# Dense weight groups in pairs over four PSUM banks, with transforms in other banks and dense statistics earlier

**Trace summary.** One profiled execution on the slowest core, in us unless ns is written; L12 is line 12 of the kernel. 1 busy time (PEld: TensorE's weight loads), 2 busy tenths in 40 slices (PEclk: granted clock), 3 DMA queues, 4 the chain that ended last, 5 costly groups with the idle time before them and its releaser, 6 DMA issues.

```text
span 1315.3 us, 23482 instructions
## 1 busy us (share of the span) xinstructions
PE 1063.1 (81%) x9508; PEld 697.5 (53%) x9508; DVE 804.1 (61%) x1702; ACT 443.2 (34%) x1027; POOL 508.2 (39%) x542
## 2 busy tenths in 40 slices
PE   2759888899979999537877878779797797977877
PEld 1656555565436446434555555555555455555555
DVE  4799888955546488834545546455464555646543
ACT  1689888852002101522222222222222222222220
POOL 5060000002670000045556555565555655556562
PEclk9689888999989999757988989889898998989889
DMA  6052000001100001221111111111111111111111
GB/s 172 8 171 70 1 1 1 1 1 56 23 19 25 25 18 32 63 75 41 41 37 48 41 42 45 39 48 43 41 45 39 47 41 42 43 43 45 39 43 29
DMA packets 48801, 55.34 MB, mean 42 GB/s; under 512 B 15543, under 2 KB 39129, under 8 KB 48182
## 3 DMA queue, kind: packets, MB, share of 16 engines
q0 software_dynamic: 16240, 31.95, 9.4%
q1 hardware_dynamic: 32454, 21.87, 5.8%
HBM read 42.10 MB, written 8.49 MB: 38 GB/s over the span
## 4 chain that ended last, share of the span: by engine, by line
PE 54%; another core or an unknown queue 17%; DVE 12%; ACT 7%; issue 5%; SPq 2%; DMA 1%; DVEq 1%
PE ps L1537 18%; PE ps L1684 14%; PE ps L1678 11%; DVE arena L1107 7%; PE ps L1663 7%; ACT arena L972 5%; SPq L681 2%; PE ps L1526 2%; PE ps L1697 1%; PE ps L1484 1%; DMA dinv_col<-dinv_scratch 1%; DVE arena L1259 1%; PE ps L1514 1%; DVE work L1118 1%
## 5 line engine op out<-in xcount | busy, mean ns | idle before, releaser
L837 POOL DMA_INDIRECT arena<-x_scratch,arena x437 | 412.1, 943 | 352.1 <-PE ps L1663 177.0
L1537 PE MATMUL ps<-arena,u 125*128 125x480 fp8e5 (+1 forms) x1575 | 366.8, 358 | 9.4 <-issue 8.0
L972 ACT COPY arena<-ps 125x400 f32<-125x400 f32 x364 | 168.3, 519 | 546.1 <-PE ps L1678 301.6
L1684 PE MATMUL ps<-arena,u 125*128 125x448 f32 x650 | 312.3, 562 | 2.8 <-ACT arena L972 1.8
L1678 PE MATMUL ps<-dinv_all,u 64*128 64x100 bf16 x4368 | 148.1, 218 | 160.9 <-ACT arena L972 127.8
L1330 DVE TENSOR_TENSOR u<-ps,arena 128x512 bf16<-128x512 bf16 x182 | 76.9, 422 | 290.3 <-PE ps L1678 146.9
L1678 PEld LDWEIGHTS ps<-dinv_all,u 64*128 64x128 bf16 x4368 | 120.2, 101 | 249.8 <-DVE u L1330 153.9
L1663 PE MATMUL ps<-hT,arena 128*128 128x160 f32 x874 | 218.0, 345 | 3.8 <-issue 3.8
L1537 PEld LDWEIGHTS ps<-arena,u 125*128 125x128 bf16 x1575 | 153.8, 98 | 120.4 <-issue 15.8
L1663 PEld LDWEIGHTS ps<-hT,arena 128*128 128x128 f32 x874 | 159.1, 208 | 93.7 <-issue 79.1
L1107 DVE TENSOR_TENSOR arena<-arena 128x2048 bf16<-128x2048 bf16 (+2 forms) x158 | 190.1, 1262 | 17.7 <-PE ps L1526 14.6
(11 more groups left out here) (187 smaller groups left out, 707.0 us busy)
## 6 DMA issues: line engine op xcount, KB each, us to landing
arena<-x_scratch,arena POOLq DMA_INDIRECT x437
arena<-hT SPq DMA_DIRECT2D x2, 1562.5 KB, 7.1
edge_scratch<-arena SPq DMA_DIRECT2D x5, 403.0 KB, 5.1
arena<-in_x_dram SPq DMA_DIRECT2D x1, 1562.5 KB
dinv_all<-dinv_scratch SPq DMA_DIRECT2D x1, 1562.5 KB, 8.5
h_scratch<-hT SPq DMA_DIRECT2D x1, 1562.5 KB, 6.8
first_term_scratch<-arena SPq DMA_DIRECT2D x1, 1562.5 KB
arena<-first_term_scratch SPq DMA_DIRECT2D x1, 1562.5 KB
```

Source lines behind the costliest of these rows:

```text
L837: nc.gpsimd.indirect_dma_start(out=gat[:, j, :], out_offset=None, in_=x1_d, in_offset=bass.IndirectOffsetOnAxis(ap=idxg[:, j:j + 1], axis= ...
L972: nc.scalar.copy(o, ps[0:BLK, octet_bank(k, w), 0:4 * ND].rearrange("p (i m) -> p m i", i=4)).then_inc(s_se, 1)
L1537: return T.matmul(ps[:, agg_bank(l, c), 0:CW[c]], u[0:BLK, s, k, :], region[:, s, 0:CW[c]], start=(first and s == 0 and k == 0), stop=(end ...
L1684: last = T.matmul(ps[:, 5, 0:NB * DN].rearrange("p (b n) -> p b n", b=NB), xb[0:BLK, s, :], sD[half][0:BLK].rearrange("p (b v) n -> p b v ...
```

**Old kernel.**

| what | value |
|---|---|
| median of 3 runs | 1309.05 us (1308.47 to 1310.14) |
| profiled execution: its own time, its span | 1317.16 us, 1315.3 us |
| mean granted TensorE clock | 0.907 |
| busy: TensorE, weight load, VectorE, ScalarE, GpSimd | 81%, 53%, 61%, 34%, 39% |
| idle of TensorE ahead of group matmuls (line 1678), whole span | 160.9 us, 127.8 us of it until a ScalarE copy of line 972 |
| TensorE busy in 900 to 1000 us | 80.47 us |
| GpSimd busy in 900 to 1000 us | 58.00 us |
| VectorE, ScalarE busy in 900 to 1000 us | 55.83 us, 24.73 us |

**Computes.**

```python
x = _layernorm(x + _L0_gnn_ref(...))               # three GCN layers, concatenated, linear
# second layer, with E = 50000 edges:
W = jnp.einsum('rb,bio->rio', w_comp, bases)       # 4 bases -> 8 relations
msg = x[edge_src] * edge_norm[:, None]
agg = jax.ops.segment_sum(msg, edge_type * N + edge_dst, num_segments=R * N)
out = jnp.einsum('rni,rio->no', agg.reshape(R, N, -1), W)
x = _layernorm(x + out)
```

**Patch.** Groups are built two in a row, one pair in banks 2 and 3 and in 6 and 7; a group waits for the copies of the group two before it. `finish` writes to the last 128 columns of bank 0, whose accumulator is narrower as the lower part now ends after four batches instead of seven, and `finish_dense` writes to bank 5, between two uses of it for dense sums. They move to tiles 15 and 10. VectorE makes the dense statistics ahead of the operands of the seventh batch (q = 6), the early part of the lower sum (`ahead_of`) in q = 7, and the statistics of the chunk in q = 8. TensorE waits at tile 15 for the dense statistics.

```diff
-    KR = QA - (-23 * QD // TPB)
+    KR = QA - (-16 * QD // TPB)
...
-    SPLIT = (P * BT) * 7 // TPB - WBACK
-    HB = 7
+    SPLIT = (P * BT) * 4 // TPB - WBACK
+    LW = P * (4 * BT - 1) // TPB + WN
+    HB = 4
...
+        def turned(bank):
+
+            return ps[:, bank, 512 - D:512] if bank == 0 else ps[:, bank, 0:D]
...
-        OCTET_BANKS = ((6, 7), (2, 6), (7, 2))
+        OCTET_BANKS = ((2, 3), (6, 7))
 
         def octet_bank(k, w):
 
-            return (6, 2)[w] if k % QD == QD - 1 else OCTET_BANKS[k % QD % 3][w]
+            return OCTET_BANKS[k % 2][w]
...
# VectorE, chunk:
                     for q in range(TB):
                         if q == 0:
                             octet(c, QA)
+                            octet(c, QA + 1)
+                        if q == 6 and rank >= 1:
+                            if rank == 1:
+                                dve.wait_ge(s_x1r, 48)
+                            stats_dense(c - 1)
                         moving(c, q, rank == 0)
...
-                        for k in range(QA + 1, end):
+                        if q == 7 and rank >= 1:
+                            ahead_of(c, HB)
+                        for k in range(QA + 2, end, 2):
                             if STEP.index(k - QA) - 1 in range(BT * q, BT * q + BT):
-                                prepare(c, k)
-                                octet(c, k)
-                        if q == 8 and rank >= 1:
-                            ahead_of(c, HB)
-                            if rank == 1:
-                                dve.wait_ge(s_x1r, 48)
-                            stats_dense(c - 1)
+                                for m in (k, k + 1):
+                                    prepare(c, m)
+                                    octet(c, m)
                         if q == 7:
                             indices(c + 1, 0, following)
-                        if q == 9:
+                        if q == 8:
                             if rank >= 1:
                                 stats(c - 1)
...
# TensorE:
                 def octet(c, k):
 
                     pe.wait_ge(s_md, 2 * (c * QD + (k + 1)))
-                    if k >= 1:
-                        pe.wait_ge(s_se, c * (2 * QD) + 2 * k - 1)
+                    if k >= 2:
+                        pe.wait_ge(s_se, c * (2 * QD) + 2 * (k - 1))
...
                     octet(c, QA)
+                    octet(c, QA + 1)
...
                         if j == DJ:
                             pe.wait_ge(s_se, c * (2 * QD) + 2 * QD)
+                            if rank >= 1:
+                                pe.wait_ge(s_dv, c)
                         if j >= DJ:
                             dense(j - DJ, half)
                         if rank >= 1:
-                            if j == 18:
-                                if rank >= 2:
-                                    pe.wait_ge(s_fv, c - 1)
+                            if j == 10:
                                 finish_dense(c - 1)
-                            if j == 24:
+                            if j == 15:
                                 pe.wait_ge(s_af, c)
-                                pe.wait_ge(s_dv, c)
                                 finish(c - 1)
                         k = QA + STEP[j + 1]
-                        if STEP[j] < STEP[j + 1] < QD and k < end:
+                        if STEP[j] < STEP[j + 1] < QD and STEP[j + 1] % 2 == 0 and k < end:
                             octet(c, k)
+                            octet(c, k + 1)
```

More of the change, by code:

```diff
@@ L57, in build_program @@
     KC = QA - (-DLEFT * QD // TPB)
-    KR = QA - (-23 * QD // TPB)
+    KR = QA - (-16 * QD // TPB)
     NP3 = 3 * NB
     ND = NB * NBLK
-    assert NCHK == DH + 1 and DN == 8 * QD and KC < QD <= KR < QA + QD - 1 and PG <= 6
+    assert NCHK == DH + 1 and DN == 8 * QD and KC < QD <= KR < QA + QD - 1 and PG <= 6 and QA % 2 == 0 and QD % 2 == 0
     PADN = 4095
@@ L242, in build_program @@
         aggD = work[:, 2, 0:NB * DN].rearrange("p (b n) -> p b n", b=NB)
-        accN = [ps[:, k, 0:NB * P].rearrange("p (b n) -> p b n", b=NB) for k in range(3)]
+        accN = [ps[:, k, 0:NB * w].rearrange("p (b n) -> p b n", b=NB) for k, w in enumerate((LW, P, P))]
+        assert LO[HB * BT] >= SPLIT and P - SPLIT + SPILL <= P and NB * LW + D <= 512
+        def turned(bank):
+            return ps[:, bank, 512 - D:512] if bank == 0 else ps[:, bank, 0:D]
         bnst = carve(A_BN, UBT * 8, fp32, 4).rearrange("p (t s) -> p t s", t=UBT)
@@ L1339, in lower @@
                 def lower(c):
-                    V.memset(aggf[:, :, ABOVE:P], 0.0)
-                    V.tensor_tensor(aggf[:, :, 0:ABOVE], accN[0][:, :, AT:P], carry[:, :, 0:ABOVE], ALU.add).then_inc(s_low, 1)
+                    V.memset(aggf[:, :, LW - AT:P], 0.0)
+                    V.tensor_tensor(aggf[:, :, 0:LW - AT], accN[0][:, :, AT:LW], carry[:, :, 0:LW - AT], ALU.add).then_inc(s_low, 1)
                     dve.wait_ge(s_low, c + 1)
@@ L1355, in ahead_of, with stats @@
                     V.tensor_tensor(aggf[:, :, ABOVE:P], accN[0][:, :, 0:AT], aggf[:, :, ABOVE:P], ALU.add).then_inc(s_af, 1)
-                def stats(c, bank=3):
+                def stats(c, bank=0):
                     dve.wait_ge(s_fin, c + 1)
                     yv = ystage[:, 1, :]
-                    link(V.tensor_tensor(yv, ps[:, bank, 0:D], x1r[:, ds(c, 1), :].rearrange("p s d -> p (s d)"), ALU.add))
+                    link(V.tensor_tensor(yv, turned(bank), x1r[:, ds(c, 1), :].rearrange("p s d -> p (s d)"), ALU.add))
                     link(V.bn_stats(fst[:, 0:6], yv))
@@ L1364, in stats, with stats_dense @@
                     V.bn_aggr(fst[:, 6:8], fst[:, 0:6]).then_inc(s_fv, 1)
-                def stats_dense(h, bank=3):
+                def stats_dense(h, bank=5):
                     dve.wait_ge(s_df, h + 1)
                     yv = ystageD[0:DN, 1, :]
-                    link(V.tensor_tensor(yv, ps[0:DN, bank, 0:D], x1rD[0:DN, ds(h, 1), :].rearrange("p s d -> p (s d)"), ALU.add))
+                    link(V.tensor_tensor(yv, turned(bank)[0:DN], x1rD[0:DN, ds(h, 1), :].rearrange("p s d -> p (s d)"), ALU.add))
                     link(V.bn_stats(fstD[0:DN, 0:6], yv))
@@ L1452, in _ @@
                 stats_dense(DH - 1, 6)
-                stats(C - 1)
+                stats(C - 1, 3)
                 norm_dense(DH - 1, False)
@@ L1687, in dense, with finish, finish_dense @@
                         last.then_inc(s_dp, 1)
-                def finish(c, bank=3):
+                def finish(c, bank=0):
                     for b in range(NB):
-                        last = T.matmul(ps[:, bank, 0:D], aggf[:, b, :], basesS[:, b, :], start=(b == 0), stop=(b == NB - 1))
+                        last = T.matmul(turned(bank), aggf[:, b, :], basesS[:, b, :], start=(b == 0), stop=(b == NB - 1))
                     last.then_inc(s_fin, 1)
-                def finish_dense(h, bank=3):
+                def finish_dense(h, bank=5):
                     pe.wait_ge(s_da, h + 1)
                     for b in range(NB):
-                        last = T.matmul(ps[0:DN, bank, 0:D], aggD[:, b, :], basesS[:, b, :], start=(b == 0), stop=(b == NB - 1))
+                        last = T.matmul(turned(bank)[0:DN], aggD[:, b, :], basesS[:, b, :], start=(b == 0), stop=(b == NB - 1))
                     last.then_inc(s_df, 1)
@@ L1756, in _ @@
                         pe.wait_ge(s_dv, DH - 1)
-                        finish(C - 1)
+                        finish(C - 1, 3)
                 pe.wait_ge(s_af, C + 1)
```

**Outcome.** New time over old: 1.0614, so slower.

The changed kernel takes 1388.84 us (median of 10 runs, 1384.23 to 1399.02) against 1308.85 us for the kernel before in the same session: a ratio of 1.0614, 95% interval 1.0576 to 1.0652. It is slower by 80 us; 1244 us had been forecast.

The account below looks back on a forecast made before the run. TensorE was taken to set the pace from about 560 us on; per chunk 9.7 - 1 - 3.6 = 5 us saved, times 13 is 65 us, so 1309 becomes 1244 us, within 1210 to 1285.

Parts of the forecast that it names:

- the wait for the copy was a wait for a bank: Ahead of group matmuls: TensorE idles 9.7 us per chunk until a ScalarE copy; pairs in four banks should remove most.
- VectorE hears of a group about 2.1 us after its start: Between pairs: VectorE starts about 2.1 us after the pair's first group, builds two in 2.4 us: 4.5 us, 1 us waiting left.
- the new wait at tile 15 costs 3.6 us per chunk: Transform moved to tile 15: VectorE makes its input behind other work, so TensorE stands some 3.6 us per chunk.
- The forecast wait for the dense statistics: At tile 15: one of two new waits, named with that for the transform's input in the strongest way to a slower kernel.
- the sum: Per chunk: 9.7 us of copy wait, less 1 and 3.6 us of waits, nets 5 us; 65 us over 13 chunks.
- The other side: At tile 15: two new waits bind VectorE and TensorE, losing over 10 us per chunk, about 1320 us; slower had chance 0.08.

**Why the prediction was wrong.**

The change was forecast to be 65 us faster (1244 us) and was 80 us slower (1388.84 us). The main cause of the measured outcome is the building of dense groups two in a row while GpSimd's gathers are under way: with that part alone undone, and four banks, transforms and statistics left where the change put them, the kernel took 1295.68 us, 93 us less and 1.3% below the kernel before. With the gathers left out after the first chunk, the whole change cost only 15 us (1161.96 against 1146.64 us).

**That the wait for the copy was a wait for a bank: the step that failed.** TensorE stood idle for 9.7 us per chunk ahead of group matmuls until a ScalarE copy came back, and the prediction held that more banks and an older copy to wait for would give most of that back. The copy was late because the group before it was late: its matmuls had not come through when the records said so. In the kernel before, run without gathers after the first chunk, copies started 0.77 us after a group's start instead of about 2.1, the wait was 0.0 us, TensorE was over 99% busy and the whole took 1146.64 us. In the changed kernel the same removal brought 1161.96 us, and gathers that landed in a buffer nobody reads, with TensorE waiting for none of them, brought back 1400.29 us. So the idle time belonged to the gathers under way. With pairs the four banks only gave it other names: it became "issue", which is time in which TensorE waited for nothing that the profile shows, and a wait for VectorE. Without pairs the same four banks gave a little: with groups one at a time and the transform's input made earlier the kernel took 1287.26 us, 22 us below the kernel before. There TensorE's idle time per chunk fell from 10.2 to 6.7 us, while its busy time rose from 45.1 to 47.2 us.

**That VectorE hears of a group about 2.1 us after its start.** The 2.1 us were read from one group, at 928.52 us. The very next one in the same trace, at 931.25 us, had its copy 5.2 us after its start:

```profile
936.46 0.90 ACT L972 COPY arena<-ps 125x400 f32<-125x400 f32 x2 [4.52 <-remote]
```

In the changed kernel the copy of the pair's second group, just ahead of tile 15, began 5.6 us after the group's recorded end, and 5.65 us after it with the unread gathers. That group's completion starts VectorE on the second group of the next pair, which stands in VectorE's order ahead of the short add that makes the transform's input.

**That the new wait at tile 15 costs 3.6 us per chunk.** There TensorE waits for that add before the transform. The wait was there, as forecast, and it was 6.0 us (71.8 us over 12 chunks); without gathers it measured 2.2 us. With the add issued right behind the dense statistics instead, ahead of the pair, the kernel took 1342.22 us, so this wait was worth 47 us of the loss with pairs. With single groups the same move was worth 8 us (1295.68 to 1287.26 us, where the runs of either kernel spread over 12 us and more), because there TensorE's idle time ahead of the transform was 28.8 us in all. The forecast wait for the dense statistics at the same tile came to 0.2 us in the 450 us looked at.

**What the sum left out.** A stop of 6 us costs more than 6 us. The granted clock fell from 1.00 (2.4 GHz) to 0.50 (1.2 GHz) in it and stayed there until some 3.5 us after the work went on. TensorE's busy time rose by 4.7 us per chunk (45.1 to 49.8 us). An estimated 3.9 us of that are the clock's, as TensorE was busy at 0.50 for 13.5 us per chunk against 5.8 us before. The sum had no term for it.

**The other side.** The strongest way to a slower kernel was named as the two waits at tile 15, ending at about 1320 us. One of them was real, but with it removed pairs still lost: 55 us to single groups under otherwise the same program (1342.22 against 1287.26 us), in idle time, nearly all of it "issue" (all idle per chunk 6.7 to 9.7 us), and in longer busy time (47.2 to 48.6 us per chunk) at a lower clock (0.94 to 0.90). Why two held groups in a row cost more than two apart was not isolated. The trace suggests that tiles queue behind both, their ends come later, and with them the release of later work; that is argued, not shown.

**What to carry to other kernels.**

Before a wait is engineered away, ask whether its releaser was itself late: here the copy began 1.4 to 5.6 us after the group's recorded end with ScalarE idle, and extra buffers could give back little. A consumer that starts long after its producer's last record, with nothing of its own to do, is the sign. A run that takes the suspected traffic away, and one that keeps the traffic but takes away the need for it, tell contention from dependence. And what feeds a moved transform must be moved ahead with it: the transform's input, made behind a pair and batches 6 and 7 in VectorE's order, cost a wait of 6 us, with a half-speed clock behind it.

**What the runs showed of the hardware.**

Matmuls of a group (64 rows, bf16, two banks alternately) came through late while GpSimd's gathers were under way, and at once without them. Without gathers a copy began 0.77 us after a group's start in both kernels. With them it began 2.1 and 5.2 us after the start in the kernel before, and 5.6 us after the end of a pair in the changed one. All of the stage was affected: 1308.85 against 1146.64 us for the kernel before, 1388.84 against 1161.96 us for the changed one.

Long holds ended once GpSimd had no further gather to issue: the copies at 936.46 us (before), 921.40 us (after) and 921.97 us (unread gathers) began 1.47, 1.33 and 1.33 us after the last gather instruction had ended. The kernel before shows a prompt group too, as it stands. The last gather had ended at 944.41 us and the next began at 947.93 us, and in between a copy began 0.77 us after its group's start:

```profile
946.46 0.73 PE L1678 MATMUL ps<-dinv_all,u 64*128 64x100 bf16 x24 [2.92 <-ACT arena L972]
...
947.23 0.94 ACT L972 COPY arena<-ps 125x400 f32<-125x400 f32 x2 [0.51 <-PE ps L1678]
```

With gathers TensorE also stopped inside groups, for 1.02 and 1.14 us in the second group of the pair at 951.19 us of the changed kernel, where the program has no wait; so at least a part of the lateness seems to lie in the matmuls and not in their signals alone. The Trainium skill, SBUF — State Buffer, section "SBUF: two separate sides", says that a DMA cannot be slowed by a compute operation or the other way round, the ports being separate. The measurement differs in its effect: the unread gathers cost 238 us (1400.29 against 1161.96 us). Whether ports have a part in that, no run shows. Which part of a gather does it (its descriptors, its writes, its signals) and whether the form of the group's matmuls matters was not tried.
